# A four-layer graph network on one core: one opening stage for tables and first node phase, and weights prepared during the passes

## The chip, the cores and the metric

The kernel runs on one core of one Trainium2 chip. The metric is the device time of one execution in microseconds (us), the median of several runs; lower is better. The core has five engines that run their own instruction streams and meet through semaphores: PE (TensorE, matrix products), DVE (VectorE), ACT (ScalarE), POOL (GpSimd) and SP (SyncE, which here only issues transfers). ACT and POOL can issue transfers too. In traces PEld is the weight load of PE, and a "q" behind an engine is its sequencer.

## The reference, cut to what matters

3125 nodes with 256 features, 50,000 edges sorted by destination. Four blocks run one after the other, each on `h = relu(layernorm(x))`, each adding to x. Together they have six attention layers of one form:

```
feat = h @ W                                   # heads x depth
el, er = sum(feat * a_src), sum(feat * a_dst)  # one number per node and head
e = leaky_relu(el[src] + er[dst])
alpha = softmax of e over the edges of one destination
out[dst] = sum(alpha * feat[src])
```

The layers have 8x32, 8x64, 1x256, 1x256, 4x128 and 1x256 features. Layer 3 adds a term from 64 edge features, layers 4 and 5 add a self loop. Between layers stand layernorm, gamma and beta, elu, relu or prelu and the residual.

## The kernel before, in words

Nodes are padded to 25 tiles of 128, edges to tiles of 128. A "walk" of 55 groups of 8 edge tiles goes over all (edge tile, node block) pairs in order of destination. The program is a row of blocks with a barrier of all engines between them: `prepare`, then node phase 0, edge pass 0, node phase 1, edge pass 1, and so on to edge pass 5 and node phase 6.

`prepare` (L150) makes the tables of the walk. Its steps depend on each other: constants are loaded, DVE finds which unit each walk step has, POOL gathers the sources and destinations (L245), ACT stores them to DRAM and loads them back shifted by one (L215 to L223), DVE marks where a destination starts and ends (L278 to L298), PE turns four tables (L336), and DVE copies them (L307).

A node phase (`node_phase`, L387) goes over the 25 tiles in a software pipeline with four buffers. SP loads the tile's inputs (L476); DVE finishes the previous layer (division by the sum of weights, norm) and writes `n_h`; POOL computes one over the standard deviation (L773, L775); PE turns the tile (L845); ACT copies it to `n_hT` (L807); PE multiplies it by `n_wx` (L858); ACT copies the result to `n_tb` (L817); SP stores it as rows of `dram_rows_table` (L495). `n_wx` holds W and, in its last columns, W times the two attention vectors. These columns are made by `weights()` (L512): SP loads W and the vectors at the phase's start (L481), DVE waits for all of them, multiplies (L518) and sums (L522). It stands behind the first stage of the first tile, in phases 5 and 6 ahead of the first tile.

Node phase 0 also makes, two groups per tile, both one-hot forms of the walk's destinations. SP loads the group's numbers spread over 128 partitions (L484, 256 KB), DVE compares them with the partition number into `onehot_nodes` (L747, kept in SBUF as bytes for all passes), DVE compares the other way into bytes (L743), and ACT stores these to DRAM (L826).

An edge pass (`edge_pass`, L892) goes over the 55 groups in slots. POOL gathers the feature rows of 8 tiles of 128 edges, one indirect transfer per tile (L1000), into a ring of four groups; it may overwrite a group once PE has summed it. SP loads masks (L980, `e_pens`) and the group's one-hot bytes (L984). In slot g DVE finds running maxima of group g (L1051 to L1080), scales messages of group g-1 (L1113), adds sums of group g-2 to `acc` (L1133), forms the exponents of group g (L1087 to L1104) and last copies the source logits of group g+1 (L1039), for which it waits for that group's rows. PE turns these logits (L1197), on which DVE's next slot waits, and sums messages with the one-hot matrix (L1237). ACT turns bytes into one-hot matrices (L1284, L1323) and scales other messages (L1316). At a pass's start DVE splits `er` (L1024, L1027) and clears `acc` (L1148).

Of the kernel before, what the change touches and what calls it, by code (L numbers as in the profile page):

```python
# [19 lines left out]
F32 = mybir.dt.float32  # L20
BF16 = mybir.dt.bfloat16
I32 = mybir.dt.int32
U8 = mybir.dt.uint8
# [25 lines left out]
MAX_ACC = 528  # L49

# [99 lines left out]
def prepare(nc, ctx, st, io, sb):  # L150

    row_of = io["walk_rows"]
    W = WALK_ROWS * P * UE
    with ExitStack() as c:
        def tmp(name, shape, dt=F32):
            return c.enter_context(nc.sbuf_tensor(name, shape, dt))

        def sem(name):
            return c.enter_context(nc.semaphore(name))

        last = tmp("last_dst", [P, UNITS - 1], I32)
        leave = tmp("leave_step", [P, UNITS - 1])
        iota_units = tmp("iota_units", [P, UNITS - 1])
        passed = tmp("passed", [P, UNITS - 1])
        step_no = tmp("step_no", [P, WALK_ROWS])
        unit_f = tmp("unit_f", [P, WALK_ROWS])
        unit_i = sb["unit_i"]
        block_f = tmp("block_f", [P, WALK_ROWS])
        block_i = tmp("block_i", [P, WALK_ROWS], I32)
        src_rows = tmp("src_rows", [P, WALK_ROWS, UE], I32)  # L170
        dst_rows = tmp("dst_rows", [P, WALK_ROWS, UE], I32)
        dst_before = tmp("dst_before", [P, WALK_ROWS, UE], I32)
        dst_after = tmp("dst_after", [P, WALK_ROWS, UE], I32)
        src_f = tmp("src_f", [P, WALK_ROWS, UE])
        dst_f = tmp("dst_f", [P, WALK_ROWS, UE])
        dst_bf = tmp("dst_bf", [P, WALK_ROWS, UE], BF16)
        starts = tmp("starts", [P, WALK_ROWS, UE])
        ends = tmp("ends", [P, WALK_ROWS, UE])
        pen = tmp("pen", [P, WALK_ROWS, UNIT, 4, P], BF16)
        other = tmp("other", [P, WALK_ROWS, UNIT, 2, P])  # L180
        chain = tmp("chain", [P, 2, WALK_ROWS, UNIT])
        chain_rows = tmp("chain_rows", [MAX_HEADS, 2, STEPS])
        goes = tmp("goes", [P, GROUPS])
        first_row = tmp("first_row", [P, P])
        psum = [c.enter_context(nc.psum_tensor(f"turn{k}", [P, 512], F32)) for k in range(4)]

        s_in, s_t, s_b, s_seq, s_sh, s_bi = (sem(n) for n in (
            "prep_in", "unit_index", "block_store", "walk_dst_store", "shifted", "block_row"))
        s_g = [sem("src_got"), sem("dst_got")]
        s_walk, s_mark, s_pen, s_turned, s_dve, s_link, s_chain, s_goes = (sem(n) for n in (  # L190
            "walk_f_ready", "marks_ready", "pen_store", "tables_turned", "prep_done",
            "chain_store", "chain_rows_in", "goes_ready"))
        blk = c.enter_context(nc.Block())

        @blk.sync
        def _(sp):
            sp.dma_start(last[:, :], io["dst_last"].partition_broadcast(P)).then_inc(s_in, 16)
            sp.dma_start(iota_units[:, :], io["iota"][0:UNITS - 1].partition_broadcast(P)).then_inc(s_in, 16)
            sp.dma_start(step_no[:, :], io["step_no"][:, :]).then_inc(s_in, 16)
            sp.dma_start(sb["ident"][:, :], io["ident"][:, :]).then_inc(s_in, 16)  # L200
            sp.dma_start(sb["iota"][:, :], io["iota"][0:P].partition_broadcast(P)).then_inc(s_in, 16)
            sp.dma_start(sb["lane"][:, :], io["lane"][:, :]).then_inc(s_in, 16)
            sp.dma_start(sb["pick"][:, :], io["pick"][:, :]).then_inc(s_in, 16)
            sp.dma_start(sb["spread"][:, :], io["spread"][:, :]).then_inc(s_in, 16)

        @blk.scalar
        def _(act):

# [1268 lines left out]
```

## Time and profile before

| | |
|---|---|
| median of 3 runs | 4302.5 us (4299.96 to 4303.68) |
| the profiled execution | 4300.93 us |
| its span, first to last instruction | 4299.1 us |
| busy: PE, DVE, ACT, POOL | 81%, 66%, 59%, 61% |
| granted TensorE clock, mean | 0.815 |

A busy share is an average over thirteen stages with different limits. Times below count from the start of the span. In a row of grouped instructions the columns are: line, engine, operation, output<-input, shape, count | busy us, mean ns of one | idle us of the engine before them, and what ended it. In a timeline they are start, duration, engine, line, operation, names, shape, count [idle before <- what ended it].

### The profile page before, as it was taken

The page shows a single profiled execution, that of the slowest core. Times are in us where ns is not written, and L with a number is a line of the kernel's source. Part 1 is how long each engine was busy: PE and PEld are TensorE (multiplying, and loading weights), DVE is VectorE, ACT ScalarE, POOL GpSimd, SP SyncE. Part 2 cuts the span into 40 slices and gives each one's busy share as a digit, 9 for nine tenths or more (in the row PEclk, how much of TensorE's full clock was granted, in tenths as well). Part 3 has the DMA queues.
Part 4 walks back from the last instruction along what each step waited for, and adds up shares of the span by engine and source line. Part 5 has one row for each costly group of instructions (what it writes and reads, how often), then busy time and mean ns, then how long its engine had stood idle before and what let it go on. Part 6 is the DMA issues. An engine that isn't in the chain of part 4 may idle for free. (4 is left out here: it accounts for less than half of the span.)

```text
span 4299.1 us, 78504 instructions
## 1 busy us (share of the span) xinstructions
PE 3471.9 (81%) x15162; PEld 2497.2 (58%) x15163; DVE 2840.2 (66%) x9434; ACT 2536.0 (59%) x7614; POOL 2629.0 (61%) x2900
## 2 busy tenths in 40 slices
PE   2488988559999977888876998865999995698894
PEld 1256666337777765666654665643777774465663
DVE  5867677768888865655554545466878888444445
ACT  0177777349999964555534555533788882455552
POOL 1277777257777607777726777724777750677772
PEclk9877777779999986777786667777999998667776
DMA  4644444257777715544454444446777763344444
GB/s 132 207 127 128 127 128 127 96 180 220 222 219 219 203 52 142 144 144 141 143 158 129 119 120 119 119 126 200 223 221 220 221 182 90 108 118 119 120 119 131
DMA packets 338188, 651.83 MB, mean 152 GB/s; under 512 B 71785, under 2 KB 200138, under 8 KB 338058
## 3 DMA queue, kind: packets, MB, share of 16 engines
q0 software_dynamic: 155168, 467.51, 39.0%
q1 hardware_dynamic: 172688, 174.30, 13.5%
q10 hardware_dynamic: 10202, 8.69, 0.6%
q14 instruction: 97, 0.79, 0.1%
q8 instruction: 33, 0.54, 0.0%
HBM read 592.44 MB, written 57.78 MB: 151 GB/s over the span
## 5 line engine op out<-in xcount | busy, mean ns | idle before, releaser
L1000 POOL DMA_INDIRECT e_rows<-dram_rows_table,src_of x2640 | 2499.7, 947 | 1164.7 <-issue 744.7
L1237 PE MATMUL e_ps_sum<-e_rows,e_onehot 128*128 128x260 f32 (+3 forms) x7040 | 2289.0, 468 | 41.3 <-DVE acc L1133 33.3
L1237 PEld LDWEIGHTS e_ps_sum<-e_rows,e_onehot 128*128 128x128 f32 x7040 | 1480.2, 227 | 327.2 <-issue 60.9
L1316 ACT ACTIVATE e_rows<-e_rows 128x64 f32<-128x64 f32 (+3 forms) x5500 | 1611.1, 377 | 0.2
L1284 ACT ACTIVATE e_onehot_T<-onehot_nodes 128x1024 bf16 (+1 forms) x330 | 347.9, 1054 | 1009.5 <-PE e_ps_logits L1207 962.9
L1133 DVE TENSOR_TENSOR acc<-acc,e_ps_sum 128x520 f32 (+3 forms) x1320 | 671.8, 509 | 253.4 <-issue 112.7
L1051 DVE TENSOR_TENSOR_SCAN e_ps_logits<-e_pens,e_ps_logits 8x128 f32<-8x128 bf16 (+2 forms) x330 | 137.9, 418 | 452.3 <-PE e_ps_logits L1197 449.0
L1323 ACT ACTIVATE e_onehot<-e_bytes_in 128x1024 f32<-128x1024 uint8 x330 | 345.7, 1047 | 55.8 <-PE e_ps_sum L1237 55.8
L1113 DVE TENSOR_TENSOR e_rows<-e_rows,e_ps_weights 128x512 f32<-128x512 f32 (+1 forms) x660 | 343.3, 556 | 0.0
L858 PE MATMUL n_ps_proj<-n_wx,n_hT 128*128 128x258 f32 (+5 forms) x1100 | 329.1, 444 | 0.0
L845 PE MATMUL n_ps_hT<-ident,n_h 128*128 128x128 f32 x400 | 85.2, 321 | 273.0 <-DVE n_h L535 207.4
L807 ACT ACTIVATE n_hT<-n_ps_hT 128x256 f32<-128x256 f32 (+1 forms) x150 | 67.7, 452 | 342.8 <-PE n_ps_hT L845 342.0
L773 POOL TENSOR_TENSOR n_small<-n_small,eps 128x1 f32<-128x1 f32 x125 | 36.5, 292 | 373.2 <-DVE n_small L529 272.7
L858 PEld LDWEIGHTS n_ps_proj<-n_wx,n_hT 128*128 128x128 f32 x1100 | 215.9, 216 | 78.9 <-issue 58.6
L1258 PEld LDWEIGHTS e_ps_chain<-e_links,spread 1*128 1x128 f32 (+2 forms) x660 | 105.2, 198 | 260.3 <-DVE e_links L1067 239.1
L1258 PE MATMUL e_ps_chain<-e_links,spread 1*128 1x16 f32 (+2 forms) x660 | 137.7, 282 | 127.1 <-DVE e_links L1067 126.7
L845 PEld LDWEIGHTS n_ps_hT<-ident,n_h 128*128 128x128 f32 x400 | 48.4, 156 | 318.2 <-DVE n_h L535 205.6
L1207 PE MATMUL e_ps_logits<-e_er_parts,e_onehot_T 128*128 x2640 | 162.9, 173 | 73.8 <-DVEq L1029 38.0
L1123 DVE TENSOR_TENSOR acc<-acc,e_ps_rho 128x256 f32 (+1 forms) x330 | 168.4, 510 | 81.2 <-DVE acc L1133 64.6
L1267 PEld LDWEIGHTS e_ps_chain<-ident,e_links 1*128 1x128 f32 (+2 forms) x660 | 116.9, 220 | 179.6 <-DVE e_top L1080 110.1
L1252 PEld LDWEIGHTS e_ps_chain<-e_ends,pick 8*128 8x128 f32 (+2 forms) x660 | 115.6, 218 | 170.2 <-DVE e_ends L1055 107.7
L1207 PEld LDWEIGHTS e_ps_logits<-e_er_parts,e_onehot_T 128*128 128x128 bf16 x2640 | 125.0, 100 | 106.4 <-issue 87.7
(163 smaller groups left out, 3440.8 us busy)
## 6 DMA issues: line engine op xcount, KB each, us to landing
e_rows<-dram_rows_table,src_of POOLq DMA_INDIRECT x2640
e_bytes_in<-dram_onehot SPq DMA_DIRECT2D x330, 128.0 KB
e_pens<-dram_pen SPq DMA_DIRECT2D x1265, 8.0 KB
n_dst_bcast<-dram_dst_local SPq DMA_DIRECT2D x55, 256.0 KB, 3.7
e_ea_in<-in_edge_attr SPq DMA_DIRECT2D x55, 256.0 KB
dram_rows_table<-n_tb SPq DMA_DIRECT2D x75, 128.5 KB, 2.5
dram_x_mid<-n_x_out SPq DMA_DIRECT2D x75, 128.0 KB, 2.2
n_in_x<-dram_x_mid SPq DMA_DIRECT2D x75, 128.0 KB, 2.5
```

The lines of the kernel that those rows point to most:

```text
L858: mm = nc.tensor.matmul(psum_f[t.b % 2][:, at:at + hi - lo], hT[:, t.b, k * P:(k + 1) * P], wx[:, k, lo:hi], start=(k == 0), stop=(k == L. ...
L1000: nc.gpsimd.indirect_dma_start(out=rows[r][:, s, 0:L.row], out_offset=None, in_=io[f"rows{n}"][:, :], in_offset=bass.IndirectOffsetOnAxis( ...
L1051: v.tensor_tensor_scan(ps_el, pens[0:R8, p, 0, :], ps_el, LOW, ALU.add, ALU.max)
L1113: v.tensor_tensor(per_head(R[:, s, 0:F], H), per_head(R[:, s, 0:F], H), ps_weights[:, s:R8:GROUP].unsqueeze(2).to_broadcast([P, H, D]), AL ...
L1123: v.tensor_tensor(per_head(A[:, 0:F], H), per_head(A[:, 0:F], H), rho.unsqueeze(2).to_broadcast([P, H, D]), ALU.mult)
L1133: v.tensor_tensor(A, A, S, ALU.add).then_inc(st["added"].sem, 1)
L1207: mm = nc.tensor.matmul(ps_er[:, s, :, :].rearrange("p h c -> p (h c)"), onehot_T[:, s, :], er_parts[:, bass.ds(blocks[s // UNIT] * H, H), ...
L1237: mm = nc.tensor.matmul(ps_sum[k % sum_bufs][:, 512 * h:512 * h + HALF], onehot[:, q, s, :], rows[r][:, s, HALF * h:HALF * (h + 1)], start ...
L1258: nc.tensor.matmul(ps_links_all, sb["spread"][0:H, :], links[0:H, 0:20].rearrange("p (d s) -> p d s", d=2)[:, :, 0:GROUP], start=True, sto ...
L1284: nc.scalar.activation(onehot_T[:, :, :].rearrange("p s e -> p (s e)"), sb["onehot_T"][:, bass.ds(g * GE, GE)], ACT.Copy).then_inc(st["tur ...
L1316: m = nc.scalar.activation(R[:, s, h * D:(h + 1) * D], R[:, s, h * D:(h + 1) * D], ACT.Copy, scale=R[:, s, F + h:F + h + 1])
L1323: nc.scalar.activation(onehot[:, q, :, :].rearrange("p s d -> p (s d)"), bytes_in[:, q, :], ACT.Copy).then_inc(st["onehot"].sem, 1)
```

## The change

- `prepare` and node phase 0 become one block, `front`, written out over 25 tiles. Its SP stream issues the walk's transfers between those of the tiles; its DVE stream does walk steps behind tiles 0, 7, 11, 13, 16 and 19. The first norm's factor 1/std is no longer applied to h but by ACT when it copies the product, and in node phase 1 by DVE in an instruction that was there.
- The one-hot forms move into edge pass 0, at the end of each DVE slot: `edges_onehot` (eight compares of 128x128 from bf16 to bytes) and `nodes_onehot` (one compare of 128x1024, as L747). Pass 0 no longer loads one-hot bytes but stores them.
- Each pass loads W and the attention vectors of the next phase ahead of its other transfers, and DVE makes the attention products in slot 0 (`weight_products`). `avec` and the scratch lie in unused columns of `acc`; in passes 1 and 4 `acc` fills all but a part of it, so the last 2872 columns are cleared only after the products.
- Where `acc` has at most 512 columns per block (phases 1, 3, 4, 6), the pass also loads gamma, beta or bias, and the first four tiles' inputs.

```
+def ahead_of(n):
+    return LAYERS[n - 1].acc <= 512
...
+def weight_products(nc, dve, st, io, sb, n):
+    v = nc.vector
+    dve.wait_ge(*st["w_in"].at(16 * len(weight_loads(io, sb, n) + (vector_loads(io, sb, n) if ahead_of(n) else []))))
+    if n < len(LAYERS):
+        L, (wx, avec, wtmp) = LAYERS[n], weight_views(sb, n)
+        F, H = L.feat, L.heads
+        for k in range(L.chunks):
+            for j in range(2):
+                at = (2 * k + j) * F
+                v.tensor_tensor(wtmp[:, at:at + F], wx[:, k, 0:F], avec[:, j, :], ALU.mult)
+        v.drain()
+        for k in range(L.chunks):
+            for j in range(2):
+                at = (2 * k + j) * F
+                v.tensor_reduce(wx[:, k, F + j * H:F + (j + 1) * H], per_head(wtmp[:, at:at + F], H), AX_X, ALU.add)
+        v.drain().then_inc(st["w_ready"].sem, 1)
...
+            for t in range(BLOCKS):
+                sp.wait_ge(pre_done, t + 1)
+                sp.dma_start(io["h_mid"][t * P:(t + 1) * P, :], h[:, t % R, :]).then_inc(s_h[t % R], 16)
+                if t + R < BLOCKS:
+                    load_x(t + R)
+                if t >= 3:
+                    store_table(t - 3)
...
+            def tile(t):
+                k = t % R
+                dve.wait_ge(s_x[k], 16 * (t // R + 1))
+                v.bn_stats(small[:, k, 0:6], x_in[:, k, :])
+                v.drain()
+                if t >= R:
+                    dve.wait_ge(inv_std, t - R + 1)
+                    dve.wait_ge(hT_ps, t - R + 1)
+                    dve.wait_ge(s_h[k], 16 * (t // R))
+                v.bn_aggr(small[:, k, 6:8], small[:, k, 0:6]).then_inc(variance, 1)
+                v.drain()
+                v.tensor_scalar(h[:, k, :], x_in[:, k, :], small[:, k, 6:7], 0.0, ALU.subtract,
+                                ALU.max).then_inc(pre_done, 1)
...
+            v.memset(sb["chain_pen"][:, :, :], 0.0)
+            units_of_walk()
+            tile(0)
+            weights()
+            for t in range(1, BLOCKS):
+                tile(t)
+                if t == WALK_AT:
+                    numbers_of_walk()
+                if t == MARKS_AT:
+                    marks()
+                if t == MARKS_AT + 2:
+                    copy_table(0)
+                    copy_table(1)
+                if t == MARKS_AT + 5:
+                    copy_table(2)
+                    copy_table(3)
+                if t == MARKS_AT + 8:
+                    chain_numbers()
+            dve.wait_ge(s_turned, 5)
+            v.tensor_copy(sb["goes_on"][:, :], ps_turn[0][:, 0:GROUPS])
+            dve.wait_ge(s_const, 48)
+            v.drain()
...
+                        act.wait_ge(proj_ps, s - R + 1)
+                    act.wait_ge(hT_ps, s + 1)
+                    nc.scalar.activation(hT[:, s % R, :], ps_hT[s % R][:, 0:DIM], ACT.Copy).then_inc(hT_sb, 1)
+                t = s - 1
+                if t >= 0:
+                    if t >= R:
+                        act.wait_ge(s_tb[t % R], 16 * (t // R))
+                    act.wait_ge(inv_std, t + 1)
+                    act.wait_ge(proj_ps, t + 1)
+                    ps, inv = ps_proj[t % 2], sb["inv_0"][:, t:t + 1]
+                    nc.scalar.activation(tb[:, t % R, :], ps[:, 0:L.row], ACT.Copy, scale=inv)
+                    nc.scalar.activation(sb["er"][:, t * H:(t + 1) * H], ps[:, F + H:F + 2 * H], ACT.Copy,
+                                         scale=inv).then_inc(table_sb, 1)
...
+                    sp.dma_start(iota[:, :], io["iota"][0:P].partition_broadcast(P)).then_inc(st["att_in"].sem, 16)
+                    spread_numbers(c, 0)
+                    spread_numbers(c, 1)
+                    sp.wait_ge(*st["oh_used"].at(1))
+                    spread_numbers(c, 2)
+                if n == 0 and c.within(3):
+                    sp.wait_ge(*st["oh_used"].at(c.no + 2))
+                    spread_numbers(c, 3)
                 if not c.within(0):
...
                     st[f"bytes{p}"].sem, 16)
+            for dst, src in weight_loads(io, sb, n + 1):
+                sp.dma_start(dst, src).then_inc(st["w_in"].sem, 16)
...
+            if ahead_of(n + 1) and node_inputs(n + 1):
+                for t in range(NODE_RING):
+                    load_node_tile(sp, st, io, sb, n + 1, slice(t * P, (t + 1) * P), t)
+            if n == 0:
+                for p in range(2):
+                    sp.wait_ge(*st[f"oh_out{p}"].at(16 * ((GROUPS + 1 - p) // 2)))
...
+            def nodes_onehot(c, ahead):
+                g, p = c.no + ahead, (c.p + ahead) % 2
+                dve.wait_ge(*st[f"oh_in{p}"].at(16 * (c.half + (c.p + ahead) // 2 + 1)))
+                v.tensor_scalar(sb["onehot_T"][:, bass.ds(g * GE, GE)], dst_bcast[:, p, :], sb["lane"][:, 0:1],
+                                None, ALU.is_equal).then_inc(st["oh_used"].sem, 1)
+            def edges_onehot(c):
+                g = c.no
+                if c.at_least(2):
+                    dve.wait_ge(*st["onehot"].at(g - 1))
+                    dve.wait_ge(*st[f"oh_out{c.p}"].at(16 * c.half))
+                for s in range(GROUP):
+                    m = v.tensor_scalar(bytes_in[:, c.p, s * P:(s + 1) * P], iota_short[:, :],
+                                        sb["dst_in_block"][:, bass.ds(g * GROUP + s, 1)], None, ALU.is_equal)
+                m.then_inc(st["oh_flat"].sem, 1)
...
-                    v.memset(sb["acc"][:, 0:BLOCKS * CW], 0.0)
+                    v.memset(sb["acc"][:, 0:acc_first], 0.0)
...
+                if n == 0 and c.within(0):
+                    edges_onehot(c)
+                if n == 0 and c.within(3):
+                    nodes_onehot(c, 3)
+                if not c.at_least(1):
+                    weight_products(nc, dve, st, io, sb, n + 1)
+                    if acc_first < BLOCKS * CW:
+                        v.drain()
+                        v.memset(sb["acc"][:, acc_first:BLOCKS * CW], 0.0)
...
-                            act.wait_ge(*st[f"bytes{q}"].at(16 * (c.half + (0 if c.p == 0 else 1))))
+                            if n == 0:
+                                act.wait_ge(*st["oh_flat"].at(g))
+                            else:
+                                act.wait_ge(*st[f"bytes{q}"].at(16 * (c.half + (0 if c.p == 0 else 1))))
...
+        front(nc, ctx, sb, io)
+        def layer(n):
+            with ExitStack() as scope:
+                def tmp(name, shape, dt=F32):
+                    return scope.enter_context(nc.sbuf_tensor(f"a{n}_{name}", shape, dt))
+                if n + 1 < len(LAYERS):
+                    sb["wx"] = tmp("wx", [P, LAYERS[n + 1].chunks * LAYERS[n + 1].proj])
+                if ahead_of(n + 1):
```

## Rows read from the trace of the kernel before

**Rows 1.** Stages: start:end length, PE PEld DVE ACT POOL busy (x), clock, DMA share, GB/s

```profile
0.00:198.30 198.30, 67.00 (x168) 41.18 (x169) 141.05 (x246) 19.87 (x76) 37.21 (x58) 0.98 0.58 174
198.30:774.90 576.60, 493.84 (x1980) 344.55 (x1980) 401.84 (x1496) 414.77 (x1595) 417.36 (x440) 0.74 0.44 122
914.00:1529.30 615.30, 568.54 (x2860) 430.93 (x2860) 515.98 (x1440) 555.25 (x2035) 417.09 (x440) 0.97 0.72 208
```

**Rows 2.** Groups of DVE instructions, 0 to 198.3 us

```profile
L743 DVE TENSOR_TENSOR n_onehot_bytes<-iota,dst_in_block 128x1024 uint8<-128x1024 f32 x55 | 67.1, 1219 | 4.0 <-DMA dram_onehot<-n_onehot_bytes 3.8
L747 DVE TENSOR_SCALAR onehot_nodes<-n_dst_bcast,lane 128x1024 bf16 (+1 forms) x55 | 41.1, 748 | 2.7 <-DMA n_dst_bcast<-dram_dst_local 2.5
L527 DVE BATCH_NORM_STATS2 n_small<-n_in_x 128x6 f32<-128x256 f32 x25 | 10.6, 424 | 7.1 <-DMA n_in_x<-in_x 6.9
L535 DVE TENSOR_SCALAR n_h<-n_in_x,n_small 128x256 f32<-128x256 f32 x25 | 10.2, 407 | 1.8 <-issue 0.4
...
L254 DVE TENSOR_SCALAR last_dst<-last_dst 128x195 int32<-128x195 int32 x1 | 0.3, 260 | 7.5 <-DMA spread<-in_spread 7.5
```

**Rows 3.** Timeline: PE in node phase 0, and in node phase 2

```profile
158.37 0.69 PE L845 MATMUL n_ps_hT<-ident,n_h 128*128 128x128 f32 x2 [2.45 <-DVE n_h L535]
...
158.85 2.02 PE L858 MATMUL n_ps_proj<-n_wx,n_hT 128*128 128x272 f32 x4
...
1551.56 1.91 PE L858 MATMUL n_ps_proj<-n_wx,n_hT 128*128 128x258 f32 x8
```

**Rows 4.** Timeline: DVE's first instruction of pass 2

```profile
1604.56 0.19 DVE L1024 CAST e_er_parts<-er 128x25 bf16<-128x25 f32 x1 [8.44 <-PEq L401]
```

**Rows 5.** The gather's line, 198 to 775 us: duration ns min/median/max, first and last start

```profile
L1000 POOL DMA_INDIRECT e_rows<-dram_rows_table,src_of x440: 942/946/1062, 199.1 to 749.2; - x147
```

**Rows 6.** Groups of DVE instructions, 198 to 775 us

```profile
L1051 DVE TENSOR_TENSOR_SCAN e_ps_logits<-e_pens,e_ps_logits 64x128 f32<-64x128 bf16 x55 | 23.1, 420 | 65.3 <-PE e_ps_logits L1197 61.9 <-issue 3.4
...
L1039 DVE COPY e_el<-e_rows 128x64 f32<-128x64 f32 x55 | 13.3, 241 | 25.1 <-DMA e_rows<-dram_rows_table,src_of 25.1
```

**Rows 7.** Timeline: two instructions of prepare, and a copy beside a gather

```profile
31.36 0.23 DVE L286 TENSOR_SCALAR pen<-starts 128x128 bf16<-128x128 f32 x1
31.50 0.22 DVE L287 TENSOR_SCALAR pen<-ends 128x128 bf16<-128x128 f32 x1
...
231.03 0.46 DVE L1039 COPY e_el<-e_rows 128x64 f32<-128x64 f32 x1 [2.84 <-DMA e_rows<-dram_rows_table,src_of]
```

**Rows 8.** Timeline: DVE at the start of pass 0

```profile
198.34 0.34 DVE L1024 CAST e_er_parts<-er 128x200 bf16<-128x200 f32 x1 [2.27 <-PEq L401]
...
210.65 0.23 DVE L1039 COPY e_el<-e_rows 128x64 f32<-128x64 f32 x1 [2.64 <-DMA e_rows<-dram_rows_table,src_of]
```

**Rows 9.** DMA issues: engine, op, count, KB each, us to landing

```profile
n_dst_bcast<-dram_dst_local SPq DMA_DIRECT2D x55, 256.0 KB, 3.7
```

**Rows 10.** Groups of DVE instructions, 774.9 us to the end

```profile
L518 DVE TENSOR_TENSOR n_wtmp<-n_wx,n_avec 128x256 f32<-128x256 f32 (+1 forms) x28 | 12.0, 495 | 18.5 <-DMA n_avec<-in_a 9.3 <-DMA n_vec<-in_beta 5.4 <-DMA n_vec<-in_prelu 3.8
L522 DVE TENSOR_REDUCE n_wx<-n_wtmp 128x1 f32<-128x256 f32 (+2 forms) x28 | 11.7, 487 | 0.4
```

**Rows 11.** Timeline: first use of a tile's inputs in phases 3, 4, 6

```profile
2188.03 0.48 DVE L653 SCALAR_TENSOR_TENSOR n_x_out<-acc,n_per_node,n_in_x 128x256 f32<-128x256 f32 x1 [1.99 <-DMA n_in_x<-dram_x_mid]
...
2847.63 0.48 DVE L658 SCALAR_TENSOR_TENSOR n_a<-acc,n_per_node,n_in_hs 128x256 f32<-128x256 f32 x1 [2.67 <-DMA n_in_hs<-dram_hs_mid]
...
4252.20 0.48 DVE L604 SCALAR_TENSOR_TENSOR n_a<-acc,n_per_node,n_vec 128x256 f32<-128x256 f32 x1 [1.84 <-DMA n_vec<-in_b]
```

**Rows 12.** Timeline: clearing `acc` and the third source-logit copy, pass 1

```profile
918.69 10.89 DVE L1148 MEMSET acc<- 128x13000 f32 x1 [2.68 <-issue]
...
947.35 0.40 DVE L1039 COPY e_el<-e_rows 128x64 f32<-128x64 f32 x1 [2.77 <-DMA e_rows<-dram_rows_table,src_of]
```

**Rows 13.** Timeline: POOL's power in node phase 0

```profile
66.99 1.64 POOL L775 TENSOR_TENSOR n_small<-n_small,minus_half 128x1 f32<-128x1 f32 x1
71.60 0.55 POOL L775 TENSOR_TENSOR n_small<-n_small,minus_half 128x1 f32<-128x1 f32 x1
```

More of the change, by code:

```diff
@@ L384, in slots_of_nodes, with node_inputs, node_width, node_tiles @@
         known(s)
+def node_inputs(n):
+    return [["x"], ["x", "h"], [], ["x"], ["x", "h", "hs"], ["table"], ["x", "table"]][n]
+def node_width(n, name):
+    return LAYERS[n - 1].feat if name == "table" else DIM
+def node_tiles(sb, n):
+    tin, at = {}, 0
+    for name in node_inputs(n):
+        size = NODE_RING * node_width(n, name)
+        tin[name] = sb["node_in"][:, at:at + size].rearrange("p (r c) -> p r c", r=NODE_RING)
+        at += size
+    return tin
+def node_sources(io, n):
+    return {"x": io["x"] if n <= 1 else io["x_mid"], "h": io["h_mid"], "hs": io["hs_mid"],
+            "table": io[f"rows{n - 1}"] if n else None}
@@ new lines, in ahead_of, with keep_vectors, load_node_tile @@
+def ahead_of(n):
+    return LAYERS[n - 1].acc <= 512
+def keep_vectors(sb, n, tmp):
+    sb["node_in"] = tmp("node_in", [P, max(NODE_RING * sum(node_width(n, name) for name in node_inputs(n)), 1)])
+    sb["vec"], sb["vec1"] = tmp("vec", [P, 512]), tmp("vec1", [P, 1])
+def load_node_tile(sp, st, io, sb, n, rows, b):
+    tin, dram = node_tiles(sb, n), node_sources(io, n)
+    for name in node_inputs(n):
+        sp.dma_start(tin[name][:, b, :], dram[name][rows, 0:node_width(n, name)]).then_inc(st[f"in{b}"].sem, 16)
@@ L395, in node_phase @@
     prev = LAYERS[n - 1] if n else None
-    loads = [["x"], ["x", "h"], [], ["x"], ["x", "h", "hs"], ["table"], ["x", "table"]][n]
+    loads = node_inputs(n)
     stores = [["h"], ["x"], [], ["x", "h"], ["x"], [], ["out"]][n]
@@ L405, in node_phase @@
         R = NODE_RING
-        width = {"x": DIM, "h": DIM, "hs": DIM, "table": prev.feat if prev else 0}
-        tin = {name: tmp("in_" + name, [P, R, width[name]]) for name in loads}
+        if not ahead_of(n):
+            keep_vectors(sb, n, tmp)
+        tin = node_tiles(sb, n)
         xo = tmp("x_out", [P, R, DIM])
@@ L726, in _ @@
                 factors()
-            if joined:
-                weights()
+            if vector_loads(io, sb, n):
+                dve.wait_ge(*st["w_in"].at(16 * len(weight_loads(io, sb, n) + vector_loads(io, sb, n))))
             def slot(behind):
@@ L1140, in slot @@
                 if not c.at_least(1):
+                    if n == 0:
+                        dve.wait_ge(*st["att_in"].at(16))
+                        v.tensor_copy(iota_short[:, :], iota[:, :])
+                        for k in range(3):
+                            nodes_onehot(c, k)
                     split_er()
@@ L1347, in edge_pass @@
         st[f"pens{p}"].base += 16 * H * ((GROUPS + 1 - p) // 2)
[L1348 removed]
+        st[f"bytes{p}"].base += 16 * ((GROUPS + 1 - p) // 2) if n else 0
     for r in range(ring):
```

614 lines of the change are left out of this document (348 added, 266 removed).

## The prediction

> **What bounds the kernel now.** I read the busy time by stage first. The stages ahead of pass 0 take 198.3 us, in which DVE works 141 us and PE 67 [rows 1]. Pass 0 takes 576.6 us with no engine full: PE 494, DVE 402, ACT 415, POOL 417. Pass 1 is PE's, 568.5 of 615.3 us. So each stage has its own limit. For the opening I read DVE's groups. Two compares per walk group make the one-hot forms, 55 x 1.219 and 55 x 0.748 us, 108 us in all; the 25 tiles need 25 x (0.424 + 0.407) = 21 us and a short third instruction each [rows 2]. For pass 0 I read the gather's line: first start 199.1, last 749.2, so (749.2 - 199.1) / 439 = 1.253 us per gather, 10.02 per group of eight, without a hole [rows 5]. Pass 0 goes at the pace of POOL's issue. DVE is close behind: over 55 slots it waits 25.1 us for gathered rows, 0.46 a slot, and 61.9 us, 1.13 a slot, for the turned source logits right after it has copied them [rows 6].
>
> **The opening stage.** What goes: the 108 us of compares, the barrier between the two blocks, and most waits of the table chain, which now lie beside tiles. What stays on DVE: 141 - 108 = 33 us of work [rows 1, 2]. A tile's three instructions, which overlapped others before, now have two drains between them; I put a tile at 1.1 us, so 27.5 us, and the table steps with drains and products at 17, an estimate: 45 us. Before, the constants kept DVE waiting 7.5 us [rows 2]; now it awaits three of eight, I say 6. PE needs per tile 0.69 + 2.02 = 2.7 us at its durations in phase 0. [...] PE starts at about 12 us, when tile 0, the first table step and the products of W are done. At the slow durations it ends at 12 + 25 x 2.7 + 4 for the tables = 84; at the fast ones DVE is the limit and ends at 54. Behind the last tile come product, copy, store and barrier, 8.4 us in phase 2 [rows 4]. So pass 0 starts between 62 and 92 us. [...] I take 70: minus 128 us. Hidden beside this: SP's some 100 transfers (unless one takes over 0.7 us to issue), POOL's 25 powers and ACT's copies.
>
> **Pass 0.** Per slot DVE gets one compare as L747, 0.75 us, and eight of 128x128. Their kin L286 and L287 follow each other in 0.14 us, so 1.1 [rows 7]; together 1.8. A copy that met a gather took 0.46 us instead of 0.241 in the mean [rows 6, 7]: POOL and DVE hold each other up. I add 0.3 a slot and take 2.1 us; if the computed address of each compare costs 0.1 more, with more meetings, 3.0. They stand behind the copy of the source logits, where DVE then waits 1.13 us for PE, so 0.97 is new. DVE's slot was 10.02 - 0.46 = 9.56 of its own and becomes 10.53, over POOL's 10.02 by 0.5; over 54 slots 28 us. Behind DVE's late masks stand PE's small products, then the sums, then the ring buffer that POOL waits for; the ring lets DVE be late by about one slot.
>
> To this comes the start. DVE began with `er` at 198.3 and copied the first source logits at 210.65, after 2.64 us of waiting [rows 8], so in 9.7 us of its own. The change puts ahead of it six loads of 1.3 MB, then two spreads of 256 KB; at the 208 GB/s that pass 1 shows [rows 1] these 1.8 MB take 8.6 us. The third spread is issued only after the first compare and takes 3.7 to land [rows 9], and DVE waits for it. 8.6 + 3.7 + 1 + 9.7 = 23 against 12.35: 11 us late. The products of slot 0 take 5 more (23.7 us in five phases [rows 10]), and some 2 are absorbed by the early waits: 14 us. Pass 0 becomes 28 + 14 = 42 us longer. Bounds: 5 (part of the start alone) and 93 (3.0 per slot is 1.87 new, 10.02 + 1.41, 76 us, and the start with most absorbed no more). What ACT and SP do for the bytes is at nothing: ACT needs a group's bytes one slot later, the byte store replaces a load, and the spread for group g+3 is issued more than a slot ahead. If a spread came late DVE would stand still with it.
>
> **Node phases 1 to 6.** DVE waits 18.5 us for weights and vectors and works 12.0 + 11.7 us on the products, while PE can't multiply its first tile: 42.2 us go [rows 10]. First inputs are waited for 1.99, 2.67 and 1.84 us [rows 11]: 6.5 us. Together 49. Late next is POOL's or ACT's answer for the first tiles; if these hold them, half is lost.
>
> **Passes 1 to 5.** The products now stand in slot 0. By count times mean, sixteen instructions are 7.9 us in passes 1 and 4, but these are the narrow ones; I take 5.5. In these passes the clearing of 2872 of 13000 columns follows, 10.89 x 2872 / 13000 = 2.4 us [rows 12]; the early clearing is that much shorter, but then rows are awaited. DVE waits 2.77 us for the rows of the third copy [rows 12]; after that PE is the limit. So 5.5 + 2.4 - 2.8 = 5 us stay in pass 1, and the same in pass 4, built alike. Passes 2 and 3 go at POOL's pace and have the ring's slack: nothing. Sum 10, bounds 2 and 16.
>
> **Sum.** 4300.93 - 128 + 42 - 49 + 10 = 4176. The profiled execution is 1.6 us under the median of 4302.5, so 4178 us.
>
> **Rivals.**
> A. The compares fit (chance 0.20). DVE's slot stays at or under POOL's 10.02, since PE gets its work later and gives back waits. Then pass 0 costs 5 us: 4178 - 37 = 4141. For it: the 1.13 us wait. Against: only 0.46 us is idle otherwise.
> B. Pass 0 costs the upper bound, 93 instead of 42 (0.22): 4229. For it: computed addresses, and a clock of 0.74 in pass 0 [rows 1] that could sink as PE idles more. (PE at slow durations throughout the opening gives 4178 + 21 = 4199, which I count with the forecast.)
> C. The weights were not what the phases waited for (0.08). 49 becomes about 20: 4207. Against: rows 10 name their transfers as what ended each wait.
> D. Slower than before (0.04): the compares stop POOL's gathers. POOL's power took 1.64 us beside DVE's compares and 0.55 at another time [rows 13], three times as long. If in each group two gathers meet the train and each grows by that factor, 2 x 0.95 more, POOL needs 3.8 us more per group, 209 us in 55. The rest of the change gives 128 + 49 - 10 = 167 us: 4302.5 + 42 = 4345. It decides from 3.0 us per group. Against: the longest of 440 gathers was 1.062 us against a median of 0.946 [rows 5], though a copy stood beside one in every slot.
>
> [...]
>
> **How the numbers follow.** Forecast 0.46, own range 4150 to 4205. With A, C and most of B the range is 4136 to 4232; beyond lie D and two extremes together. Within 0.2% (8.6 us, about what measurement tells here) 0.01, slower 0.04, faster 0.95.
>
> **What would show it.** Right: pass 0's first gather at 62 to 92 us; gathers of pass 0 further apart than 10.02 us per group by idle that PE's sums end, not by longer gathers; DVE's wait for turned logits down from 61.9 to under 15; no wait on weights in phases 1 to 6; passes 1 and 4 longer by about 5. Wrong: a median gather well over 0.946 (D), an unbroken row of gathers (A), an opening over 95 us.

## The result, and the profile after

The changed kernel takes 4253.2 us (median of 4 runs, 4251.6 to 4253.6) against 4302.4 us: a ratio of 0.989, with a 95% interval of 0.9877 to 0.9902. It is 49 us faster; 124 us were forecast, and the range ended at 4232 us. The stages ahead of pass 0 and pass 0 itself, then pass 1, in the profile after (same columns as [rows 1]):

```profile
0.00:72.70 72.70, 37.95 (x168) 28.98 (x169) 38.53 (x135) 24.67 (x76) 23.02 (x58) 0.88 0.68 177
72.70:728.70 656.00, 510.56 (x1891) 354.67 (x1892) 507.58 (x1920) 399.10 (x1530) 425.11 (x440) 0.65 0.46 132
886.00:1473.00 587.00, 536.19 (x2709) 405.03 (x2709) 494.34 (x1395) 531.23 (x1939) 416.20 (x440) 0.96 0.76 219
```

The opening fell from 198 to 73 us, as forecast. The windows of the two passes end with the pass's last gather, while those of [rows 1] run on 25 us (pass 0) and 34 us (pass 1) behind it, so their lengths don't compare. From the start of the first gather to the end of the last, pass 0 grew from 551 to 655 us. The gather's line (answers [rows 5]) and the groups of VectorE in pass 0 (answer [rows 6]):

```profile
L1226 POOL DMA_INDIRECT e_rows<-dram_rows_table,src_of x440: 940/946/2801, 73.5 to 727.8; - x147
```

```profile
L1249 DVE TENSOR_SCALAR e_bytes_in<-e_iota_short,dst_in_block 128x128 uint8<-128x128 bf16 x424 | 89.9, 299 | 0.0
L1377 DVE TENSOR_TENSOR acc<-acc,e_ps_sum 128x264 f32 x204 | 86.4, 423 | 48.4 <-issue 28.6 <-PE e_ps_sum L1496 19.0
L1239 DVE TENSOR_SCALAR onehot_nodes<-e_dst_bcast,lane 128x1024 bf16 x48 | 36.3, 756 | 0.0
...
L1295 DVE TENSOR_TENSOR_SCAN e_ps_logits<-e_pens,e_ps_logits 64x128 f32<-64x128 bf16 x54 | 22.2, 411 | 26.2 <-issue 25.2 <-PE e_ps_logits L1456 1.0
...
L1283 DVE COPY e_el<-e_rows 128x64 f32<-128x64 f32 x54 | 12.0, 222 | 2.5 <-issue 2.1
```

VectorE's wait for the turned logits has gone from 61.9 to 1.0 us, and its wait for rows from 25.1 to nothing. But two waits have appeared that no engine and no transfer ends: "issue", 25.2 us at the scan and 28.6 at the first addition (14.4 before). They don't lie evenly. I measured each slot from one copy of source logits to the next. Before, slots of pass 0 take 9.1 to 10.9 us (one 11.6 at the end). After, eleven slots, exactly every fourth from the ninth on, take 15.97 us in the mean, and the 41 others behind the second take 10.70. This is one of the long slots, in the timeline of VectorE:

```profile
376.05 0.22 DVE L1283 COPY e_el<-e_rows 128x64 f32<-128x64 f32 x1
376.27 1.66 DVE L1249 TENSOR_SCALAR e_bytes_in<-e_iota_short,dst_in_block 128x128 uint8<-128x128 bf16 x8
377.84 0.74 DVE L1239 TENSOR_SCALAR onehot_nodes<-e_dst_bcast,lane 128x1024 bf16 x1
380.95 0.42 DVE L1295 TENSOR_TENSOR_SCAN e_ps_logits<-e_pens,e_ps_logits 64x128 f32<-64x128 bf16 x1 [2.37 <-issue]
...
384.52 0.43 DVE L1377 TENSOR_TENSOR acc<-acc,e_ps_sum 128x264 f32 x1 [2.15 <-issue]
...
391.79 0.21 DVE L1283 COPY e_el<-e_rows 128x64 f32<-128x64 f32 x1
```

The pass's code is a loop over four slots, `slots_of_pass`, so the long slot is the one in which VectorE branches back. The DMA queues of the trace show what happens there. Queue q14 carries instructions in packets of 8 KB (0.55 MB in 67). The first line is pass 0 before, the second pass 0 after (packets, MB, share of 16 engines):

```profile
q14 instruction: 14, 0.11, 0.1%
```

```profile
q14 instruction: 67, 0.55, 0.3%
```

Over the 11 turns of the loop 5.4 packets fall in a turn, against 0.5 before. Four of them come at the branch back, some 3 us apart (184, 187, 190, 193 us in one turn). VectorE has 288 instructions in a turn after the change and 209 before. PE, which works 11.35 of the 16 us in such a slot, is granted less clock there: 0.50, and 0.71 over the next three slots (over the eleven long slots 0.54 in the mean, over the others 0.72):

```profile
473.50:489.50 16.00, 11.35 (x37) 7.77 (x36) 10.03 (x37) 7.55 (x30) 7.90 (x8) 0.50 0.38 106
489.50:521.50 32.00, 28.48 (x110) 19.96 (x109) 27.84 (x109) 22.73 (x89) 22.82 (x24) 0.71 0.51 145
```

The node phases go as forecast in kind. PE's wait for its first normalised tile was 24.05 us in phase 1 and 19.76 in phase 4 before, and is now:

```profile
768.79 0.69 PE L679 MATMUL n_ps_hT<-ident,n_h 128*128 128x128 f32 x2 [13.76 <-DVE n_h L393]
```

```profile
2818.70 0.69 PE L679 MATMUL n_ps_hT<-ident,n_h 128*128 128x128 f32 x2 [8.57 <-DVE n_h L393]
```

### The profile page after: what moved, and what is told of

Read it like the earlier page. It is cut to its first block and busy times, and to the rows that moved or that the text cites. A ratio compares the mean times of both kernels' runs of the same rounds, so it can differ in the third digit from the quotient of the medians.

```text
span 4250.9 us, 78975 instructions
## 1 busy us (share of the span) xinstructions
PE 3483.9 (82%) x15162; PEld 2516.4 (59%) x15163; DVE 2859.7 (67%) x9821; ACT 2540.2 (60%) x7614; POOL 2623.4 (62%) x2900
## 5 line engine op out<-in xcount | busy, mean ns | idle before, releaser
L1496 PE MATMUL e_ps_sum<-e_rows,e_onehot 128*128 128x260 f32 (+3 forms) x7040 | 2314.4, 472 | 44.1 <-DVE acc L1377 34.8
L692 PE MATMUL n_ps_proj<-a_wx,n_hT 128*128 128x258 f32 (+1 forms) x1000 | 278.8, 422 | 0.0
L1511 PE MATMUL e_ps_chain<-e_ends,pick 8*128 8x17 f32 (+2 forms) x660 | 151.4, 305 | 98.4 <-DVE e_ends L1299 97.5
L692 PEld LDWEIGHTS n_ps_proj<-a_wx,n_hT 128*128 128x128 f32 x1000 | 185.4, 204 | 73.4 <-issue 59.6
L679 PE MATMUL n_ps_hT<-ident,n_h 128*128 128x128 f32 x350 | 69.0, 305 | 152.6 <-DVE n_h L393 102.6
L648 ACT ACTIVATE n_hT<-n_ps_hT 128x256 f32<-128x256 f32 (+1 forms) x125 | 58.1, 465 | 212.8 <-PE n_ps_hT L679 212.0
L1526 PE MATMUL e_ps_chain<-ident,e_links 1*128 1x1 f32 (+2 forms) x660 | 149.3, 294 | 31.4 <-DVE e_top L1324 27.7
```

What stands on the lines that cost most here:

```text
L692: mm = nc.tensor.matmul(psum_f[t.b % 2][:, at:at + hi - lo], hT[:, t.b, k * P:(k + 1) * P], wx[:, k, lo:hi], start=(k == 0), stop=(k == L. ...
L1496: mm = nc.tensor.matmul(ps_sum[k % sum_bufs][:, 512 * h:512 * h + HALF], onehot[:, q, s, :], rows[r][:, s, HALF * h:HALF * (h + 1)], start ...
L1511: nc.tensor.matmul(ps_ends_all, of_head, ends[0:R8, 0:2 * GROUP + 1], start=True, stop=True).then_inc(st["ends_ps"].sem, 1)
L1526: nc.tensor.matmul(ps_carry, links[0:H, :], ident[0:H, 0:H], start=True, stop=True)
```

## The experiments

Theory 1: at the branch back VectorE must fetch its instructions anew, since a turn of its loop has become too long, and waits for them. (A turn is one round of the loop, four slots.) Theory 2: the added compares overload VectorE, or hold GpSimd; the loop has no part in it. All ratios below are to the kernel before, from runs on the same chip; its median was 4298.8 to 4303.0 us on the chips used. The *excess* of the gathers is what the 440 gathers of pass 0 took beyond 0.946 us each, added up.

**e1: the same work without the loop.**

```diff
-            slots_of_pass(slot, dve, ring)
+            slots_of_pass(slot, dve, ring, loop=n > 0)   # pass 0: 57 slots one after another
```

> The changed kernel, but VectorE's instructions of pass 0 stand one after another, without the loop of four slots. In the changed kernel every fourth slot of pass 0 takes 15.5 to 16.9 us, the others 10.2 to 11.5, VectorE's turn of the loop has 288 recorded instructions (209 before) and 5.4 fetches of 8 KB of instructions fall in a turn (0.5 before). Theory 1 (instructions fetched at the branch back): the long slots go, 11 x 5.3 = 58 us; pass 0 falls from 655 to about 595, the run takes about 4190. Theory 2 (the added compares overload VectorE or stop GpSimd, and the loop has no part in it): pass 0 stays at 650 to 660 and the run at 4245 to 4260.

Measured: 4199.8 us, ratio 0.977 (0.9754 to 0.9787). Pass 0 took 600.4 us. The slots that were long take 10.85 us, the others 10.68. Theory 1 holds and theory 2 falls as the cause of the long slots. The code was fetched here too, 31 packets in the pass: those of VectorE came one by one, some 24 us apart, and no slot stands out. Fetching in a row made no slot long here; with the branch back, slots of 15.97 us came. Unrolling also turns computed addresses into fixed ones, so the next runs keep the loop. The gathers changed with it: their excess is 42.1 us, against 8.9 in the changed kernel.

**e2: the same number of instructions, less time in them.**

```diff
-                    m = v.tensor_scalar(bytes_in[:, c.p, s * P:(s + 1) * P], iota_short[:, :],
+                    m = v.tensor_scalar(bytes_in[:, c.p, s * P:s * P + 16], iota_short[:, 0:16],
...
+                        v.memset(bytes_in[:, :, :], 0)      # once, ahead of the pass
```

This kernel leaves out seven eighths of each byte mask, so its output is not the layer's.

> The changed kernel with the eight compares of a group over 16 columns in place of 128, after one clearing of the bytes; the masks are incomplete by that. The number of instructions stays, their time falls by some 0.8 us a slot. Theory 1 (instruction fetch at the branch back): every fourth slot still takes about 15 us, the fetches stay at 5 a turn, pass 0 falls by at most 0.6 x 54 = 32 us, to 623 or more; run 4220 to 4253. [...]

Measured: one run, 4235.7 us. Every fourth slot still takes 15.76 us, 67 packets of instructions fall in pass 0 as in the changed kernel, and the other slots shrink to 10.38 us. The time of the compares is not what makes the long slots.

**e3: one compare for a group in place of eight.**

```diff
-                for s in range(GROUP):
-                    m = v.tensor_scalar(bytes_in[:, c.p, s * P:(s + 1) * P], iota_short[:, :],
-                                        sb["dst_in_block"][:, bass.ds(g * GROUP + s, 1)], None, ALU.is_equal)
+                v.tensor_tensor(bytes_in[:, c.p, :].rearrange("p (s d) -> p s d", s=GROUP),
+                                iota[:, :].unsqueeze(1).to_broadcast([P, GROUP, P]),
+                                sb["dst_in_block"][...].unsqueeze(2).to_broadcast([P, GROUP, P]), ALU.is_equal)
```

> The changed kernel with one compare of 128x1024 per group (the form it had in node phase 0, 1.22 us) in place of eight of 128x128 (1.66 us together). A turn of the loop loses 28 compares and some register operations: about 232 to 260 recorded instructions. Theory 1: if the fetches go with the count, the long slots go too, pass 0 falls to about 575 to 590, run 4175 to 4190; if the count is still too high, pass 0 falls by about 20 only. Theory 2: the saved 0.4 us a slot is all, 22 us: pass 0 about 633, run 4230.

Measured: 4182.0 us (4171.7 to 4192.2), ratio 0.9716 (0.9699 to 0.9733). A turn has 232 instructions, pass 0 shows 11 packets between 72 and 662 us, no slot stands out (10.64 against 10.50), and pass 0 takes 589.6 us. Its queue line:

```profile
q14 instruction: 11, 0.09, 0.0%
```

**e4: is it the count?** The kernel before, with empty instructions in the loop.

```diff
+                if not c.known:
+                    for k in range((13, 0, 10, 13, 10, 20)[n]):
+                        v.memset(spare[0:1, k:k + 1], 0.0)
```

> The kernel before the change, with empty VectorE instructions (clearing one number, some 0.06 us each) in every slot inside the loops: 13, 0, 10, 13, 10 and 20 in passes 0 to 5. A turn then has 261, 209, 242, 249, 257 and 274 recorded instructions. Theory 1: from some count on, near 256, fetches appear (about 5 a turn) and one slot in four grows by 4 to 6 us, so 45 to 65 us more in passes 5, 0 and perhaps 4, nothing in passes 1 to 3: run 4380 to 4470. Theory 2: only the instructions' own time, at most 0.8 us a slot where VectorE is close to the limit (pass 0: 0 to 25 us), nothing elsewhere: run 4303 to 4330.

Measured: one run, 4303.3 us; no pass fetches more than before, with up to 274 instructions a turn. Theory 1 as I had put it, with a limit near 256, is wrong. Either the limit lies between 274 and 288, or it is not the count alone. In e1's trace 19 packets come some 24 us apart from 172.8 to 604.9 us, with 119 to 137 recorded instructions of VectorE from one to the next, 128 in the mean of the 18 stretches (three more packets fall between them; their rows name no engine). From this I put a packet of 8 KB at 128 instructions, so 64 bytes for one: an estimate. A loop of 288 would then touch three or four such pieces according to where it begins. So the next pair.

**e5: the changed kernel, its loop 64 instructions further on.**

```diff
+                        for k in range(64):
+                            v.memset(spare[0:1, k:k + 1], 0.0)
                         dve.wait_ge(*st["att_in"].at(16))
```

> The changed kernel with 64 empty VectorE instructions (4 us, beside the 14.8 us wait for the column numbers) once, ahead of pass 0. The loop's 288 instructions per turn stay as they are, but stand 64 instructions, half a fetch of 8 KB (128 instructions of 64 bytes), further on. The padded kernel showed that 274 instructions a turn need not stall. Theory 1a (what decides is where the loop lies against the pieces in which instructions are fetched; 288 at offset 61 touches one piece more than it does at 125, with an unknown start): the fetches and long slots go, pass 0 about 595, run 4190 to 4200. Theory 1b (the count alone decides, somewhere between 274 and 288): fetches stay at 5 a turn, run 4250 to 4258.

Measured: 4195.7 us, ratio 0.9755 (0.9738 to 0.9773). The turn still has 288 instructions, but pass 0 shows 12 packets, and slots of 10.83 and 10.80 us; it takes 602.1 us. Sixty-four instructions that do nothing, once, save 57 us. The eight compares hold few gathers here: the excess is 6.6 us. Apart from slots 0 to 2, 58 gathers met only them in their first 0.95 us and took 0.95 us in the mean; in e1, where the same eight compares follow each other at the same 0.20 us but with fixed addresses, 62 such gathers took 1.31 us in the mean. Why, no run shows.

**e6: six loops of equal length at six places.**

```diff
+                    for k in range((0, 93, 63, 53, 67, 32)[n]):      # once, ahead of the loop
+                        v.memset(spare[0:1, 32 + k:33 + k], 0.0)
...
+                    for k in range((20, 20, 22, 23, 18, 24)[n]):     # in every slot of the loop
```

> The kernel before the change, with 18 to 24 empty VectorE instructions in every slot of the loops, so that each of the six loops has 289 or 290 instructions a turn, and 0 to 93 empty ones once ahead of each, so that the loops begin at 28, 49, 70, 92, 113 and 6 (modulo 128 instructions) of VectorE's program. Theory 1a: only the one or two loops whose start is near the one that stalled (61) fetch some 5 times a turn, passes 1 and 2 by offset 49 and 70, each 20 to 65 us longer; the others stay at 0.5 a turn: run 4340 to 4440. Theory 1b: all six loops fetch and grow by 3 to 6 us a turn: run 4500 to 4700.

Measured: one run, 4418.6 us. Only passes 1 and 2, whose loops begin at 49 and 70 (instructions of the built program, modulo 128), fetch and grow: 672.7 and 586.8 us, against 582.5 and 556.5 in e4. Passes 0, 3, 4 and 5 (28, 92, 113, 6) take 551.0, 550.4, 564.0 and 550.2 us, as in e4 within 2 us. The queue in passes 1, 2 and 3:

```profile
q14 instruction: 69, 0.57, 0.3%
...
q14 instruction: 65, 0.53, 0.3%
...
q14 instruction: 11, 0.09, 0.1%
```

Theory 1a holds. All loops seen fit one rule, worked out from these runs: a loop fetches when it touches four pieces of 128 instructions and not when it touches three; the unknown offset of the program's start must then be 47 to 57. This is a fit to 3 loops that fetched and to those of 209 to 290 instructions that did not, with the 128 estimated from e1; why the fourth piece should count, no run shows. Length counts beside the place: by the records of the traces, e4's loop of 242 instructions in pass 2 begins at 44 modulo 128, between the three that fetched (34, 49 and 53 in this count), and did not fetch. The price depends on what stands behind VectorE: 90 us for 11 turns in pass 1, where slots have no slack, 30 in pass 2, 53 in pass 0 (changed kernel against e5).

What the runs show of the stall is its size: 5.4 packets and some 5.7 us a turn (15.97 us against 10.24 before). On this queue the packets were of 8 KB, and in e1 they came one at a time. So that place and length together decide is shown; the size of the piece is not.

**What sets the 10.5 us that remain with one compare?** The forecast said VectorE's own slot, 10.53 us. The next runs start from e3.

**e7: pass 0's column numbers ahead of the weights in SyncE's queue.**

```diff
+            if n == 0:
+                sp.dma_start(iota[:, :], ...)
+                spread_numbers(c0, 0)
+                spread_numbers(c0, 1)
             for dst, src in weight_loads(io, sb, n + 1):
```

> The version with one wide compare per group, and pass 0's column numbers and first two spreads issued by SyncE ahead of the next phase's weights, not behind them. VectorE waited 14.8 us for the column numbers at the start of pass 0. Theory (start of pass 0 held by the order of SyncE's queue): first copy of source logits comes about 8 us earlier after the first gather than in the wide version (24.2 us), run 4172 to 4176. Rival (the products in slot 0 and the rows are what is late): no change, 4180 to 4184.

Measured: 4174.6 us (4170.3 to 4179.4), ratio 0.9705 (0.9689 to 0.9721). The first copy came 2.4 us earlier (21.8 us behind the first gather), not 8, as VectorE then waited 5.7 us for the third spread. The time lies in the theory's range, but the step that it rested on came to a third. Against e3 the intervals overlap: a gain is not shown.

**e8: the two compares of a slot apart**, the one for the masks ahead of `exponents`.

```diff
                     messages(u, r, 4, 8)
+                if n == 0 and c.within(3):
+                    nodes_onehot(c, 3)
```

> As the version before it, and the compare of 128x1024 that makes the turned masks stands ahead of the exponents, apart from the compare that makes the bytes. In the wide and the unrolled version gathers that meet the two compares in a row end 0.13 us after the last of them and take up to 2.4 us; the excess is 33 to 42 us over pass 0, 0.6 to 0.76 us per group. Theory (GpSimd can't come in between two compares that follow each other, and its lengthened gathers set the slot of 10.5 us): the excess falls below 20 us, pass 0 by 10 to 15 us. Rival (VectorE's own work sets the slot): the excess falls but pass 0 stays within 4 us.

Measured: 4179.4 us, ratio 0.9718 (0.97 to 0.9737); pass 0 585.7 us (587.6 in e7). The excess of the gathers over 946 ns each was 31.9 us, not under 20. It was 33.3 in e7, so it hardly fell: theory and rival both missed there, and the run does not decide what sets the slot. It does show that the excess doesn't come from the two compares standing in a row: apart, each held gathers of its own. Behind slots 0 to 2, gathers that met only the bytes' compare in their first 0.95 us took up to 2.09 us, and those that met only the masks' up to 1.32.

**e9, e10, e11: an earlier start, less work on VectorE, and both**, added to e7.

```diff
-                        for k in range(3):
-                            nodes_onehot(c, k)
                     split_er()
...
                     v.memset(sb["acc"][:, 0:acc_first], 0.0)
+                    if n == 0:
+                        nodes_onehot(c, 0)
+                        nodes_onehot(c, 1)
...
+                if n == 0 and not c.at_least(1):
+                    nodes_onehot(c, 2)
...
-ACT_STEPS = [[1, 4, 6], ...
+ACT_STEPS = [[1, 3, 4, 6], ...
```

> The version with one wide compare and the reordered queue, and at the start of pass 0 VectorE splits er and clears acc (3 + 6 us) before it makes the first two turned masks; the third stands ahead of the first bytes. In the version before it VectorE waited 15.5 us for column numbers and spreads ahead of that work, and copied the first source logits 21.7 us after the first gather. Theory (the waits and the clearing can overlap): this lag falls to 12 to 15 us and the run to 4164 to 4169. Rival (the products of slot 0 or the rows of later groups take it back): pass 0 shorter by under 3 us, run 4172 to 4177.

> The version with one wide compare and the reordered queue, and one message step of eight more in pass 0 on ScalarE (four, not three; 8 x 0.22 us a slot there, which is busy 7.3 us of 10.5), one less on VectorE (0.35 us a slot). Theory A (VectorE's own work sets the slot of 10.5 us): the slot falls by 0.3 us, pass 0 by 16 us, run about 4160. Theory B (GpSimd's lengthened gathers set it, 10.02 + 0.6 us per group): the slot stays within 0.1 us, pass 0 within 5 us. Both limits stand close: a fall of 5 to 12 us says that the second took over.

> Both edits together. If they are independent the gains add: pass 0 shorter than with the wide compare and the reordered queue alone (587.6 us) by the sum of what each gives; run 4150 to 4165.

Measured: 4183.6 us, ratio 0.9715 (0.9693 to 0.9736); 4180.6, 0.9715 (0.9698 to 0.9731); 4178.6, 0.9709 (0.9692 to 0.9726). In e9 the first copy of source logits came 16.0 us behind the first gather instead of 21.8, yet pass 0 took 589.3 us (587.6 in e7), and the run lies above both forecasts. The sum expected of e11 did not come either. In e10 slots stayed at 10.54 us in the middle of the pass (10.52 in e7), and VectorE's saved time turned into waits. Theory B of e10 holds. In e9 and e11 GpSimd's gathers form one row without a hole, so less work on VectorE can't shorten it unless it also holds the gathers less: 440 x 1.253 = 551 us, plus an excess of 39 us in e9, is 590.

The excess comes from gathers that meet the compares, as in this stretch of e3's timeline:

```profile
382.60 1.21 DVE L1248 TENSOR_TENSOR e_bytes_in<-e_iota,dst_in_block 128x1024 uint8<-128x1024 f32 x1
383.00 1.63 POOL L1226 DMA_INDIRECT e_rows<-dram_rows_table,src_of  x1 [0.30 <-issue]
383.73 0.74 DVE L1239 TENSOR_SCALAR onehot_nodes<-e_dst_bcast,lane 128x1024 bf16 x1
```

The gather would have ended at 383.95. It ends at 384.63, 0.16 us behind the second compare (384.47): it waited through the end of one and the whole of the next.

**e13 to e16: compares that read PSUM.** The control e13 has both compares between the messages and the exponents, where a PSUM bank is free; e14 reads the column numbers from PSUM, e15 the lane number too, e16 has four steps on ScalarE besides.

```diff
-                                iota[:, :].unsqueeze(1)
+                                ps_weights_all[:, 128:256].unsqueeze(1)      # e14, e15, e16
...
-                v.tensor_scalar(sb["onehot_T"][...], dst_bcast[:, p, :], sb["lane"][:, 0:1],
-                                None, ALU.is_equal)
+                v.tensor_tensor(sb["onehot_T"][...], dst_bcast[:, p, :],      # e15, e16
+                                ps_weights_all[:, 256:257].to_broadcast([P, GE]), ALU.is_equal)
```

> The version with one wide compare and the reordered queue; both compares of a slot stand between the messages and the exponents. It is the control for the next three. Both theories: gathers lengthened by 30 to 40 us over pass 0, pass 0 585 to 592 us, run 4172 to 4182.

> As the control, but the compare for the bytes reads the column numbers from PSUM. Before the change VectorE's messages, which read one operand from PSUM, never lengthened a gather by more than 0.12 us. Theory B (gathers wait for a VectorE instruction that takes its operands from SBUF alone, and this sets the slot): only the masks' compare of 0.75 us is left to meet, excess 5 to 20 us, pass 0 by 10 to 25 us shorter than the control, run 4150 to 4168. Rival (any long VectorE instruction that writes SBUF holds a gather): excess 30 to 40, pass 0 within 4 us of the control.

> As the one before it, and the compare for the turned masks is one of two tensors, with the lane number read from PSUM: about 1.2 us in place of 0.75. Theory B: excess under 6 us; GpSimd is back at 10.02 us per group, and VectorE's slot (about 9.7 + 0.5 with its waits gone) stands close beside it: pass 0 between 556 and 580 us, run 4142 to 4168. Rival: excess 35 or more, pass 0 590 to 610.

> As the one before it, with four message steps of pass 0 on ScalarE, 0.35 us a slot less on VectorE. Theory B: now that gathers are free VectorE's work counts: pass 0 shorter than without this by 5 to 15 us where VectorE was late, down to 556 to 565. Rival: no change against the run before it.

Measured: 4208.5 us (0.9786, 0.9769 to 0.9802), 4210.9 (0.9796, 0.978 to 0.9812), 4244.9 (0.9871, 0.9855 to 0.9888), 4240.7 (0.9864, 0.9848 to 0.9881). The excess of the gathers is 39.0, 18.4, 3.9 and 1.5 us. Behind slots 0 to 2 of e14, 39 gathers met only the compare that reads PSUM and took 0.95 us, while those that met only the masks' compare, 32, took 1.29; in e15 49 met both and took 0.95. So in these runs the gathers were held by the compares that read SBUF alone. For the two-tensor compare only the operand was changed; for the masks' compare its form changed with the operand, so there the two are not told apart. But all four times missed. The control is 34 us slower than e7, where I had expected no change. The compares had stood where they covered VectorE's wait for turned logits, and ahead of the exponents they don't: between 150 and 650 us 27.3 us of that wait are back. The wait for PE's chain (`e_bound`) grew too, from 4.3 to 19.4 us there, mostly in every fourth slot, which takes 12.08 us. Pass 0 takes 612.9, 610.3, 643.6 and 642.9 us in the four. VectorE sets it there, e15's masks take 1.20 us in place of 0.74 and its slot 11.64 in place of 11.08, and freeing the gathers gains nothing. That a free gather would make e7 faster is argued, not shown.

**e12: the changed kernel again**, on the chip of e9 to e11.

> The changed kernel as it is, on the same chip as the versions above: 4250 to 4256, every fourth slot of pass 0 long, 5.4 fetches a turn.

Measured: 4251.0 us, ratio 0.9879 (0.9862 to 0.9896), every fourth slot 15.99 us. The versions with one compare are some 70 us below it.

## Why the prediction was wrong, step by step

- **The opening** held in its sum: first gather at 73.5 us against 70, 125.6 us gone against 128, with PE at mean clock 0.88. That it came so near is partly luck: VectorE worked 38.5 us where 45 were forecast, and its waits (inputs, constants, 1/std, the tables from DRAM) came to some 23 us where 6 were. PE's slow and fast durations, with which the forecast reached its 62 and 92 us, both came: a tile's four products took 2.02 us at 15.69 us and 1.08 at 36.11, 31.8 us in all for the 25 tiles. The fast ones were the author's estimate, and what brings PE to them no run shows.
- **Pass 0** is the step that failed: +42 was forecast with an upper bound of 93, +104.1 measured. Its parts:
  - The start: the first copy of source logits comes 24.3 us behind the first gather, before 11.6: +12.7 against 11. The column numbers behind the weights were awaited for 14.8 us.
  - The first two slots, with the products: +1.2 against 5 less 2 absorbed.
  - The 41 ordinary slots: 10.70 against 10.02, +28. The forecast had 28 for 54 slots at 10.53.
  - The eleven slots with the branch back: 15.97 against 10.24, +63. This is the step that the forecast had at nothing without a reason: its term "per slot" counted what the added instructions take, and not that they also lengthen the loop's code by 79 instructions. No rival had it; rival B came nearest in its time (4229) for other reasons, computed addresses and a falling clock. The clock did fall (0.74 to 0.65). It was 0.69 in e1 and 0.70 in e3, without the long slots, but 0.69 in e2 too, with them: how much of the fall is theirs is not shown.
  - Between the last copy and the last gather: -0.8.
- **The same step, its cause:** without the stall but in the form that was forecast, with eight compares (e5), pass 0 grew by 51.0 us, not 42. The slot was VectorE's as forecast, 10.80 us against 10.53, with some 45 us of holes between gathers and an excess of 6.6 us. With one compare (e3) it grew by 38.5; that this is close to 42 is luck, as the slot was then GpSimd's with lengthened gathers, 10.02 + 0.6. The eight compares were put at 1.1 us; they took 1.66.
- **Rival D** was wrong in its size and sign and right in its mechanism: the longest gather of the changed kernel took 2.80 us (1.062 before; it met the four products of slot 0, 2.5 us in a row), the median stayed at 0.946, and the excess was 8.9 us in all, behind waits for the ring. It became the limit only once the rest was mended.
- **Node phases:** -39.2 against -49. By phase 5.8, 9.4, 4.8, 10.2, 7.9 and 1.1 us. From VectorE's last addition to PE's first projection 42 us went in phases 1 to 5, as the 42.2 of the products and their waits said. Of the 6.5 us for first inputs, the 1.99 and 2.67 of phases 3 and 4 were counted twice, as they had passed beside the wait for weights; of phase 6's 1.84, 1.1 went. In phase 1 what is late next is the norm chain, and 2 us come back over its tiles.
- **Passes 1 to 5:** +12.4 against +10; pass 1 +5.7 and pass 4 +5.5 against 5 each.
- Sum: -125.6 + 104.1 - 39.2 + 12.4 = -48.3 us, as the two profiled spans. With e5's pass 0 in it (+51.0) the same sum gives -101, and e5 measured -103 in its median: the forecast's range holds for the kernel without the stall.

Of what should have shown it: the wait for turned logits, the median gather, the weights and passes 1 and 4 came as written; the holes between gathers came too, ended by PE's sums, but in the long slots what stood behind the sums was VectorE waiting for code (2.37 + 2.15 us in the one shown).

## What to carry to other kernels

A price for instructions added inside a loop has a second part beside their time: where the code of a turn came to touch a fourth piece of 128 instructions, by the fit to these runs, every branch back paid 3 to 8 us here (30 to 90 us for 11 turns). Count the engine's instructions per turn before and after, look at the instruction queue's packets per turn, and prefer one wide instruction to eight narrow ones (4182.0 us in e3, 4195.7 in e5). A shift of the loop by 64 instructions mended it in e5, but the next edit ahead of it can undo that: of e6's six loops of equal length two fetched. And measure the slots of a pass one by one: the mean of 11.82 us behind the second hid that three slots in four took 10.70, near the forecast's 10.53.

## What the runs showed of the hardware that was not expected

- 288 instructions a turn cost 57 us more at one place of the program than 64 instructions further on (4253.2 and 4195.7 us).
- A gather of 0.95 us took up to 2.1 us when it met two compares of 1.22 and 0.75 us that followed each other, and ended 0.15 us behind the second: it did not come in between them. The wide compare with an operand in PSUM held no gather, at the same 1.21 us (e14: 39 gathers that met only it took 0.95 us).
- Eight compares 0.20 us apart held gathers with fixed addresses (e1, excess 42.1 us) and hardly with computed ones in the loop (e5, 6.6 us).
- Instructions fetched in a straight line, a packet of 8 KB every 24 us, cost no stall (e1, slots of 10.85 and 10.68 us).
- An edit with no stall of its own can cost 34 us by its place alone (e7 to e13), by leaving a wait uncovered.
